# A new opening for an attention kernel: roots on ScalarE, later small loads, one diagonal block computed first

## The edit

The root of the variance comes from `exp(-0.5 * ln(v + eps))` on ScalarE instead of a power on GpSimd, in five chunks instead of four; the Newton step stays on GpSimd, and VectorE adds eps for its own reciprocal. A fourth block is normalised by ScalarE, in half blocks between the roots, and GpSimd subtracts its low part in one instruction. The small loads (weights, biases, gamma) are issued after the preparation of all blocks. TensorE sums x of all blocks and scores two tiles before it waits for the flag. The four diagonal tiles of own block 0 move from the end of the program to just after the first tiles of block 0, with contexts of the two tiles before them two and three steps later instead of four. The preparation of blocks, the gathering of sums and the final normalising get new step numbers.

```diff
+EARLY = (0,)
+SHORT = {2: 2, 3: 3}
+AHEAD = ()
...
+            if g == 0 and blk in EARLY:
+                for t in range(TPB):
+                    add("direct", blk * TPB + t, blk, t, True, t == 0, t == TPB - 1)
+                accs.append(blk)
...
     for i in range(QB):
+        if i in EARLY:
+            continue
         for t in range(TPB):
...
-    BY_ACT = 3
+    BY_ACT = 4
...
-            at_step.setdefault(tile.k + LAG, []).append(tile)
+            at_step.setdefault(tile.k + SHORT.get(tile.k, LAG), []).append(tile)
...
-        TURN_SLOTS = 3
+        TURN_SLOTS = 4
...
-        CHUNKS = [0, 1, 3, 5, 8]
+        WHOLE = [2, 5, 7, 7]
+        GATHERED = [3, 6, 8, 8]
+        OWNED = [3, 6, 8, 9]
+        SPREAD = [4, 7, 9, 9]
+        NORMALISED = [4, 7, 10]
+        CHUNKS = [0, 1, 2, 3, 4, 8]
+        PREPARED_AT = {3: 4, 6: 5, 9: 6, 11: 7}
...
-                nc.gpsimd.tensor_tensor(r0[:, s], ve[:, s], half[:, s], ALU.pow).then_inc(pow_done, 1)
...
+            def root(n):
+
+                act.wait_ge(ag_done, CHUNKS[n + 1])
+                s = chunk(n)
+                nc.scalar.activation(ln[:, s], mv[:, s, 1], ACT.Ln, bias=eps[:], scale=2.0 ** -LN_DOWN).then_inc(ln_done, 1)
+                act.wait_ge(ln_done, n + 1)
+                nc.scalar.activation(r0[:, s], ln[:, s], ACT.Exp, bias=down[:], scale=-0.5).then_inc(root_done, 1)
...
-            normalise(0)
+            first, second = range(TPB // 2), range(TPB // 2, TPB)
+            root(0)
+            normalise(0, first)
+            root(1)
+            normalise(0, second)
+            root(2)
             high_transposed(0)
-            normalise(1)
+            normalise(1, first)
+            root(3)
+            normalise(1, second)
             high_transposed(1)
+            normalise(2, range(TPB))
+            high_transposed(2)
             low(0)
-            normalise(2)
-            high_transposed(2)
-            act.wait_ge(par_in, 16 * 5)
-            nc.scalar.mul(nb2[:], b2c[:], -1.0).then_inc(par_done, 1)
+            root(4)
+            normalise(3, range(TPB))
+            high_transposed(3)
             low(1)
+            row_of_x()
...
-            dve.wait_ge(ve_done, len(CHUNKS) - 1)
-            chained(nc.vector.reciprocal(d1, ve[:]))
+            chained(nc.vector.tensor_scalar(d1, mv[:, :, 1], EPS, None, ALU.add))
+            chained(nc.vector.reciprocal(d1, d1))
...
-            for i in range(NB - 2):
+            for i in range(NB - 1):
                 sums_x(i)
             turned_low(0)
+            sums_x(NB - 1).then_inc(xs_ps, 1)
...
-            scores(tiles[0])
+            turned_low(1)
+            for k in range(GROUP):
+                scores(tiles[k])
             wait_apart(pe, (flag_done, 1))
...
-            turned_low(1)
-            scores(tiles[1])
             turned_shifts()
             for k in range(GROUP, TILES + LAG):
-                if k == 2 * GROUP:
-                    sums_x(NB - 2)
-                if k == 3 * GROUP + 1:
-                    sums_x(NB - 1).then_inc(xs_ps, 1)
```

More of the change, by code:

```diff
@@ L30 @@
 VAR_SAFE = 1e-3
+LN_DOWN = 46
 Tile = namedtuple("Tile", "k kind row blk t v cx acc first last o kept taken pair bank before")
@@ L140, in attention_gate_kernel @@
     GROUPS = OTHERS // PER_GROUP
-    OWN0 = TILES - QB * TPB
-    OWN_ACC0 = len(accs) - QB
+    LATE = [i for i in range(QB) if i not in EARLY]
+    OWN0 = TILES - len(LATE) * TPB
+    accs_of = [[n for n, blk in enumerate(accs) if blk == b] for b in range(QB)]
+    copied = [0]
+    for tile in tiles:
+        diagonal = tile.kind == "direct" and tile.pair is None
+        copied.append(copied[-1] + bool(tile.kept or (diagonal and tile.t < TPB - 1)))
     PAIR0 = others[-1].k + 1
@@ L212, in attention_gate_kernel @@
             "p (u t n) -> p u t n", u=2, t=TPB)
+        s_early = weight[:, QB * BLK // 2:QB * BLK // 2 + TPB * BLK].rearrange("p (t n) -> p t n", t=TPB)
         fold_f32 = keep[:, 0:2 * BLK // KEEP_COLS, :].rearrange("p s n -> p (s n)").rearrange("p (u n) -> p u n", u=2)
@@ L234, in attention_gate_kernel @@
         ve = sb("ve", [P, NT], F32)
-        half = sb("half", [P, NT], F32)
+        eps = sb("eps", [P, 1], F32)
+        down = sb("down", [P, 1], F32)
+        ln = sb("ln", [P, NT], F32)
         r0 = sb("r0", [P, NT], F32)
@@ L241, in attention_gate_kernel @@
         offset = sb("offset", [P, BY_ACT * TPB], F32)
-        negm = sb("negm", [P, (BY_ACT - 1) * TPB], F32)
+        negm = sb("negm", [P, BY_ACT * TPB], F32)
         nbias = sb("nbias", [P, NT], F32)
@@ L307, in attention_gate_kernel @@
         ve_done = sem("ve_done")
-        pow_done = sem("pow_done")
+        ln_done = sem("ln_done")
+        root_done = sem("root_done")
         rs_pool = sem("rs_pool")
@@ L388, in attention_gate_kernel @@
         block = ctx.enter_context(nc.Block())
-        CHUNKS = [0, 1, 3, 5, 8]
+        WHOLE = [2, 5, 7, 7]
[5 more added lines that the diff above has]
+        PREPARED_AT = {3: 4, 6: 5, 9: 6, 11: 7}
         PARTS = [slice(0, BLK // 2), slice(BLK // 2, BLK)]
         def prepares(tile):
[L395 to L398, removed]
+            return PREPARED_AT.get(tile.k, 0)
         def normalised(i):
@@ L443, in copies_by, with mirrored @@
         def copies_by(tile):
-            return len(keeping) + tile.blk * (TPB - 1) + min(tile.t + 1, TPB - 1)
+            return copied[tile.k + 1]
+        def mirrored(tile):
+            return s_early if tile.blk in EARLY else s_mem[:, LATE.index(tile.blk) % 2]
         def cols(blk):
@@ L462, in _ @@
                 sp.dma_start(x_in[:, i], xt[b]).then_inc(x_ld[i], 16)
[L463 to L468, removed]
             def shifts_across(b):
@@ L482, in _ @@
                     continue
-                if i == 2:
-                    shifts_across(1)
                 wait_apart(sp, (xTl_done, TPB * (i + 1)))
@@ L487, in _ @@
                                        xTl[:, n:n + TPB, :].rearrange("p t c -> p (t c)")).then_inc(xl_across[i - 2], 16)
-                if i == 2:
-                    shifts_across(2)
-                    shifts_across(3)
+                if i > 2 and i <= QB + 1:
+                    shifts_across(i - 2)
             wait_apart(sp, (xrow_done, 1))
@@ L497, in _ @@
                     sp.dma_start(x_part[:, k, :], row_dram[:, k * P:(k + 1) * P].rearrange("t p -> p t")).then_inc(row_in, 16)
+            sp.dma_start(w1T[:], w1t.rearrange("(k p) r -> p k r", p=P)).then_inc(par_in, 16)
+            sp.dma_start(w2T[:], w2t).then_inc(par_in, 16)
+            sp.dma_start(b1c[:], b1.rearrange("(r a) -> r a", a=1)).then_inc(par_in, 16)
+            with nc.allow_non_contiguous_dma(reason="a few hundred bytes"):
+                sp.dma_start(b2c[:], b2.rearrange("(k p) -> p k", p=P)).then_inc(par_in, 16)
+            sp.dma_start(gam[:], gamma.rearrange("(a g) -> a g", a=1).broadcast_to([P, 1])).then_inc(par_in, 16)
             for p in range(PAIRS):
@@ L520, in _ @@
             nc.gpsimd.memset(identf[:], 0.0).then_inc(consts, 1)
-            nc.gpsimd.memset(half[:], -0.5).then_inc(consts, 1)
+            nc.gpsimd.memset(eps[:], EPS * 2.0 ** -LN_DOWN).then_inc(consts, 1)
+            nc.gpsimd.memset(down[:], -0.5 * LN_DOWN * math.log(2.0)).then_inc(consts, 1)
             nc.gpsimd.memset(ones[:], 1.0).then_inc(consts, 1)
@@ L525, in _ @@
             nc.gpsimd.memset(zones16[:], float(2.0 ** -Z_DOWN)).then_inc(consts, 1)
-            pool.wait_ge(consts, 6)
+            pool.wait_ge(consts, 7)
             nc.gpsimd.affine_select(out=identf[:], in_=identf[:], compare_op=ALU.not_equal, fill=1.0, base=0,
@@ L534, in guarded @@
                 nc.gpsimd.tensor_scalar(ve[:, s], mv[:, s, 1], EPS, None, ALU.add).then_inc(ve_done, 1)
-            def power(n):
-                pool.wait_ge(ve_done, n + 1)
-                s = chunk(n)
-                nc.gpsimd.tensor_tensor(r0[:, s], ve[:, s], half[:, s], ALU.pow).then_inc(pow_done, 1)
+                if CHUNKS[n] < BY_ACT:
+                    nc.gpsimd.tensor_scalar(negm[:, s], mv[:, s, 0], -1.0, None, ALU.mult).then_inc(ve_done, 1)
             count = [0]
@@ L552, in roots @@
                 s = chunk(n)
-                pool.wait_ge(pow_done, n + 1)
+                pool.wait_ge(root_done, n + 1)
+                pool.wait_ge(ve_done, min(2 * (n + 1), 2 * BY_ACT + 1))
                 chained(nc.gpsimd.tensor_tensor(r1[:, s], r0[:, s], r0[:, s], ALU.mult))
@@ L560, in roots @@
                 chained(nc.gpsimd.tensor_tensor(rs[:, s], r3[:, s], r0[:, s], ALU.mult))
[L561 to L564, removed]
+                nc.gpsimd.tensor_tensor(offset[:, s], negm[:, s], rs[:, s], ALU.mult).then_inc(rs_pool, 1)
             def low_transposed(i):
@@ L584, in add_sums @@
                                     ).then_inc(z_added[v % E_SLOTS], 16)
-            for n in range(2):
+            for n in range(3):
                 guarded(n)
-                power(n)
```

(100 more changed lines are left out.)

## What the kernel has to compute

```python
# x: (4, 256, 64, 64), so C = 256 channels and N = 4096 tokens per image
mu = jnp.mean(x, axis=1, keepdims=True)
var = jnp.var(x, axis=1, keepdims=True)
x_flat = ((x - mu) * jax.lax.rsqrt(var + EPS)).reshape(B, C, H * W)
correlation = jnp.einsum('bcn,bcm->bnm', x_flat, x_flat)
attn = jax.nn.softmax(correlation, axis=-1)
context = jnp.einsum('bcm,bnm->bcn', x_flat, attn).reshape(B, C, H, W)
s = jnp.mean(context + x, axis=(2, 3))
h = jax.nn.relu(s @ w1.T + b1)
cw = jax.nn.sigmoid(h @ w2.T + b2)
out = x + gamma * (context * cw[:, :, None, None])
```

## Baseline

| what | value |
|---|---|
| time, median of 3 runs | 423.77 us (423.53 to 426.18) |
| profiled execution, slowest core | 421.6 us span (cores 416.8 to 421.6) |
| TensorE matmuls busy | 391.8 us, 93% |
| VectorE busy | 345.6 us, 82% |
| ScalarE busy | 275.5 us, 65% |
| GpSimd busy | 115.6 us, 27% |
| chain that ended last | TensorE 68%, VectorE 12%, issue 7%, ScalarE 4%, DMA 4% |

### One profiled run, no edit

One profiled execution on the slowest core, in us unless ns is written; L12 is line 12 of the kernel. 1 busy time (PEld: TensorE's weight loads), 2 busy tenths in 40 slices (PEclk: granted clock), 3 DMA queues, 4 the chain that ended last, 5 costly groups with the idle time before them and its releaser, 6 DMA issues.

```text
span 421.6 us, 6718 instructions; the slowest of 8 cores (416.8 to 421.6 us)
## 1 busy us (share of the span) xinstructions
PE 391.8 (93%) x2114; PEld 190.9 (45%) x2114; DVE 345.6 (82%) x603; ACT 275.5 (65%) x619; POOL 115.6 (27%) x155
## 2 busy tenths in 40 slices
PE   5696999999999999999999999869999999999980
PEld 0132445445445455455554545324444445566650
DVE  4889667879989989999999999958787786558985
ACT  2767497787776877876968777846567675345510
POOL 3886322213122222222223131321222122033100
PEclk9988999999999999999999999989999999999986
DMA  8857322534435343535354444995797986955306
GB/s 239 222 88 128 76 51 50 89 63 70 81 60 90 56 85 61 100 52 100 63 88 77 76 80 70 162 163 101 134 141 127 124 158 113 249 95 103 62 0 200
DMA packets 59606, 43.71 MB, mean 104 GB/s; under 512 B 44913, under 2 KB 45233, under 8 KB 59570
## 3 DMA queue, kind: packets, MB, share of 16 engines
q0 software_dynamic: 13392, 24.39, 34.3%
q1 hardware_dynamic: 46178, 18.89, 21.6%
HBM read 6.43 MB, written 2.10 MB: 20 GB/s over the span
## 4 chain that ended last, share of the span: by engine, by line
PE 68%; DVE 12%; issue 7%; ACT 4%; DMA 4%; POOL 2%; SPq 2%; DVEq 0%; ACTq 0%; POOLq 0%
PE ps L1133 30%; PE ps L1158 24%; PE ps L1175 8%; DVE cacc L901 3%; DVE weight L921 3%; ACT e_ring L722 2%; DVE t_ring L864 2%; PE ps L1139 2%; DMA store<-xt 1%; DMA keep<-keep 1%; DVE store L1062 1%; POOL xTl L571 1%; DMA xl<-xTl 1%; ACT eh_ring L717 1%; SPq L473 1%
## 5 line engine op out<-in xcount | busy, mean ns | idle before, releaser
L583 POOL DMA_DIRECT2D zsum<-e_ring x93 | 81.2, 873 | 257.8 <-ACT e_ring L722 244.9
L864 DVE SCALAR_TENSOR_TENSOR t_ring<-ps,shift 128x512 f32<-128x512 f32 x104 | 71.5, 688 | 50.9 <-PE ps L1133 41.2
L1133 PE MATMUL ps<-xh 128*128 128x512 f16 (+3 forms) x288 | 105.5, 367 | 5.9 <-DMA xl<-xTl 3.6
L717 ACT ACTIVATE eh_ring<-t_ring 128x512 f16<-128x512 f32 x104 | 65.3, 628 | 63.1 <-DVE t_ring L864 45.6
L676 ACT ACTIVATE store<-ps,nbias 128x512 f32<-128x512 f32 x128 | 86.4, 677 | 30.4 <-DVE weight L921 29.0
L1133 PE MATMUL ps<-xh,xl 128*128 128x512 f16 (+3 forms) x288 | 105.4, 367 | 0.0
L1133 PE MATMUL ps<-xl,xh 128*128 128x512 f16 (+3 forms) x288 | 105.4, 367 | 0.0
L921 DVE SCALAR_TENSOR_TENSOR weight<-store,rz_row,weight 128x512 f32<-128x512 f32 x120 | 89.5, 746 | 0.8
L1158 PE MATMUL ps<-eh_ring,xTh 128*128 128x512 f16 x208 | 79.6, 383 | 1.3 <-DVE el_ring L872 1.3
L1158 PE MATMUL ps<-el_ring,xTh 128*128 128x512 f16 x208 | 79.8, 384 | 0.0
L1158 PE MATMUL ps<-eh_ring,xTl 128*128 128x512 f16 x208 | 79.6, 383 | 0.0
(11 more groups left out here) (118 smaller groups left out, 346.5 us busy)
## 6 DMA issues: line engine op xcount, KB each, us to landing
zsum<-e_ring POOLq DMA_DIRECT2D x93, 256.0 KB, 3.4
store<-xt SPq DMA_DIRECT2D x8, 512.0 KB, 8.7
store<-xq SPq DMA_DIRECT2D x4, 512.0 KB, 9.1
out<-store SPq DMA_DIRECT2D x7, 256.0 KB, 3.7
keep<-keep SPq DMA_TRANSPOSE x24, 3.6
out<-store SPq DMA_DIRECT2D x2, 128.0 KB, 2.6
xh<-xTh SPq DMA_TRANSPOSE x8, 3.3
xl<-xTl SPq DMA_TRANSPOSE x6, 3.1
```

Of the source, the lines that this page charges most:

```text
L583: nc.gpsimd.dma_start(zsum[:, z_copy[v], cols(tile.blk)], e_ring[:, v % E_SLOTS, :], accum_op=ALU.add).then_inc(z_added[v % E_SLOTS], 16)
L717: nc.scalar.activation(eh_ring[:, v % RING, :], t_ring[:, v % EXPONENTS, :], ACT.Exp).then_inc(eh_done, 1)
L864: nc.vector.scalar_tensor_tensor(t_ring[:, tile.v % EXPONENTS, :], ps[:, tile.bank, :], float(2.0 ** (-2 * XS)), shift[:, cols(tile.blk)], ...
L1133: last = nc.tensor.matmul(wide(ps[:, slot, new:]), a[:, tile.row, k, :], channels(c, k, tile.blk * TPB + len(kept), TPB - len(kept)), star ...
```

## A guess before measuring

TensorE was taken to bound the kernel almost throughout, so opening losses are paid in full. 8.7 + 0.5 - 3.7 = 5.5 us, from 423.8 to about 418.3 us, likeliest 418.2, range 415.0 to 421.0 us.

## Timing with the edit

Run time went down by 1.0%.

The changed kernel takes 419.92 us (419.24 to 420.19, 4 runs) beside 423.65 us for the kernel before: a ratio of 0.990, 95% interval 0.9875 to 0.9926. That is 3.7 us, where 5.5 were forecast. Times are medians of the fast runs, as some executions fall into a slower state of the chip, and the ratios come from all fast runs and are not quotients of the medians.

A forecast was written before the change was run, and what follows sets the result against it.

The forecast's parts named there:

- TensorE sets the end from its first tiles on: Whole kernel: TensorE, busy 93% of the span, bounds it from almost the first score tile to the last context.
- The old opening pays 8.7 us: Opening: two sums of x (1.88, 1.98 us), 3.55 us idle, 1.3 us slow context; the change can take all 8.7 us.
- ScalarE leaves TensorE 3 to 4 us short over the diagonal tiles: Early diagonal tiles: waits for ScalarE's exponentials and copies give back about 3 to 4 us, 3.7 in the sum.
- The shorter root chain lets the third score tile start 0.5 us earlier: Opening: the shorter root chain may let the third score tile start some 0.5 us earlier.
- The diagonal block is only moved, and the end keeps its order: End to front: the block's scores, contexts and copies reappear in front, the end keeps its order of sums; no term in the sum.
- The 70% for faster by over 1%: Whole kernel: chance 0.70 of faster by over 1%, beside 0.27 within 1% and 0.03 slower by over 1%.

## Afterwards

### Why the prediction was right, and where it was wrong

The main cause of the outcome: the new opening gains 7.8 us on TensorE, and 5.0 are given back later, 3.7 at the pair tiles, where an instruction fetch now falls among DMA transposes, and 1.3 in the last tiles. That leaves 2.8 us at the last context of the mean core in the two profiled executions, and 3.7 us of 423.65 in the timed medians.

- **TensorE sets the end from its first tiles on: right.** What the opening gained reached the first pair tile at 258 us unchanged: the changed kernel, with 9.1 us more work done, was 1.35 us behind the other at the second group and 1.35 us behind it there.
- **The old opening pays 8.7 us: two sums of x (3.9), an idle wait (3.55), one context at half clock (1.3): right as a list, only partly as a sum.** The wait and the half-clock context are gone. The sums, put back by themselves, cost 2.7 us of time and 3.0 us at the second group, not 3.9, and part of that is a wait for the row they make. The list was read from core 5 alone. The 3.55 us wait is 2.5 us in the mean of the eight cores, but all the others also waited 0.4 to 2.3 us ahead of their second tile; idle time from the first score tile to the second group fell from 4.4 to 2.0 us. All eight cores had half-clock stretches of 3.4 or 6.8 us in the old opening and none in the new; my estimate from TensorE's busy time, less what was moved, is 1.9 us and not 1.3. Work of 4.6 us (the sums, and the turning of the second low part) moved ahead of the first score tile, which came only 1.05 us later: 3.6 us. Together that is 7.8.
- **ScalarE leaves TensorE 3 to 4 us short over the diagonal tiles: wrong in size.** The waits were 0.43, 0.50 and 0.59 us, and the clock stayed at its full level. They add up to 1.5 us, with 0.4 to 1.0 us more ahead of the third score tile. Net of the 3.7 the forecast had 5.5 us for the opening; it gained 7.8.
- **The shorter root chain lets the third score tile start 0.5 us earlier: too small.** It started at 25.46 us in the mean and not 27.01, 1.55 us earlier; the new order of work ahead of it has a part in that, and the two weren't separated.
- **The diagonal block is only moved, and the end keeps its order: this is the step that failed.** The forecast put this move at nothing, but it shifts the program. With the block put back at the end and the rest of the change kept, the kernel took 418.68 us where the whole change took 420.68 us on the same chip; so 5.2 of the 7.8 us come without the block, and the block by itself costs 2 us. Of the 3.7 us at the pairs 1.3 to 1.4 us are lost without the block too, and stay open.
- **What it costs at the pairs is shown.** The exponentials of a pair are turned by DMA transposes, and TensorE waits for the fourth of them. With the block moved, a 16 KB instruction fetch fell 11.2 to 12.1 us behind the first pair tile, among the transposes, on every core; the wait grew to 5.4 us on core 0 (2.3 before), and the granted clock fell to half during it. Right behind the fetch the core's whole DMA traffic fell from some 180 GB/s to 10 to 57 for about 1.2 us. With 108 dummy TensorE instructions ahead of everything, which move the fetch out, first to ninth pair tile took 28.4 us and not 31.9, and the kernel 418.2 us and not 419.9 (here the two intervals overlap). The same 108 instructions in the kernel before moved the fetch in: 32.5 us and not 28.2, and 426.3 us in place of 423.5, which is clear of the noise. The Trainium skill, in "Runtime: NRT & Kernel Launch", section "Instruction fetch mechanics", says that instructions are refilled in blocks of 16 KiB, 256 of them, through a DMA queue, and that the cost of a boundary is mostly hidden. The trace agrees: queue 8 carries 17 packets of 16 KB for 4228 matmuls and weight loads, and 108 instructions shift a fetch by some 12 us in a stretch where successive fetches lie 24 to 30 us apart. For the cost the measurement decides: here a fetch at the wrong place went with a loss of 3.5 to 4.3 us.
- **What it costs at the end (1.3 us in the first pair of traces, 1.9 in the second) is told from the traces and not by an experiment.** On cores with no half-clock stretch among these tiles the part took 58.2 us before and 50.3 after, 7.9 less with 9.1 less to do. TensorE has two new waits there: 0.5 us for VectorE's normalising of a context, whose step now lies directly ahead of the gathering of sums, and 0.2 us for VectorE's sum of x; one of 0.3 us is gone. And the scores and transposes of the three diagonal blocks left take 12.5 us where those of four took 15.8, so 3.3 us were saved and not 3.9. The rest goes with a half-clock stretch, which costs 1.1 to 1.5 us on a core: six cores had it before and five after in the first pair of traces, four without the early block and seven with it in the second.
- **The range of 415 to 421 us held the time.** The 70% for faster by over 1% rested on a gain of 5.5 us with nothing lost later: the ratio is 0.990, with an interval from 0.7% to 1.25% faster, just at that bound. Two errors of opposite sign stand behind a time only 1.7 us off: the opening gained 2.3 us more than its 5.5, and 5.0 us were lost unforeseen.

What stays open: why the pairs took 29.5 and 29.6 us in the two traces of the kernel without the early block and not 28.2, with the fetch in its old place, while the whole change with its fetch moved out took 28.4; on one of its cores, with the fetch 26.3 us behind the first pair tile, the wait was 5.3 us, and the DMA rate fell to 50 to 80 GB/s for some 2 us with no fetch near. The fetch isn't the only thing that can delay these transposes.

### What to carry to other kernels

Moving work from the end of a program to its front saves no time by itself on a bound engine, but it moves every instruction in between, and with them the fetches of code; look in the DMA view at what an instruction fetch of the bound engine overlaps, before and after. If a stretch that waits for small DMA transfers got slower though nothing ahead of it changed, insert as many dummy instructions in idle time as the edit moved and see whether it recovers. Measure the parts of a bundled change one by one: here the most intricate part, the early block, cost 2 us where the rest gained over 5.

### What the runs showed of the hardware that was not expected

One instruction fetch, a packet of 16 KB on queue 8 that took 0.9 to 2.2 us, went with a median landing of five DMA transposes of 6.4 us against 4.2 us on core 0 (4.4 with the fetch moved away), although it is under 1% of the DMA time of the stretch. The accumulating transfers around it were late as well, 5.7 against 4.8 us:

```profile
zsum<-e_ring POOLq DMA_DIRECT2D x5, 256.0 KB, 5.7
```

The Trainium skill, in "DMA: Bandwidth & Descriptors", section "Queues, rings and completion order", has each DMA engine drain a whole packet of one queue before it turns to the next. A packet of 1 to 2 us on one engine would then hold up the part of a transpose that this engine carries. The trace is in line with that and shows more: behind the fetch the rate of all the core's DMA traffic together fell to 57, 33, 14 and 10 GB/s in four slices of 0.3 us, from some 180. This dip stood at the same place on all eight cores in both kernels with the fetch there, and on none where the fetch lay elsewhere. Why the whole traffic stops isn't shown.

The clock added to the cost: within an idle time of 5.4 us the granted clock fell to half, for 6.8 us on that core, 3.6 of them behind the wait, and the twelve matmuls there took 4.52 us where they took 2.75 with the fetch moved away. The 54 one-column matmuls took 1.49 us together, in time in which TensorE waited for x; the second group came 0.3 us earlier with them in one kernel and 0.6 us later in the other.
